# The last sums of a recommender kernel: all turns behind the second layer, and the last bias through TensorE

### What does this kernel compute?

```python
x = (emb - bn_mean) * rsqrt(bn_var + eps) * bn_weight + bn_bias
V0 = x.reshape(B, 40, 8)
A = relu(relu(V0.mean(-1) @ se_w1.T) @ se_w2.T)
Vse = V0 * A[:, :, None]
# for all 780 pairs i < j of fields: (V @ w_bl)[i] * V[j]
p = concatenate([bilinear_all(Vse, w_bl), bilinear_all(V0, w_bl)], axis=1)
h = relu(p.reshape(B, -1) @ d_w1.T + d_b1)     # 12480 -> 1024
h = relu(h @ d_w2.T + d_b2)                    # 1024 -> 512
out = sigmoid(h @ d_w3.T + d_b3)               # 512 -> 1
```

### What does the change do?

The bias of the last 256 columns is no longer added by VectorE. Its rounded part and its remainder are put into rows 0 and 32 of a tile of zeros (`b2_parts`), at the 86th tile, and a matmul of ones with that tile opens the accumulation of the last half. All turns move behind the second layer; each takes the column of both batch tiles at once, so the result is two rows of 128, which the sigmoid and the output DMA take as they are. GpSimd sets the ones and zeros ahead of its weight loads.

```diff
-    y_row = sb("y_row", [1, NB])
+    y_row = sb("y_row", [BTILES, P])
...
+            nc.gpsimd.memset(ones[:].bitcast(f32), 1.0).then_inc(b2_cleared, 1)
+            nc.gpsimd.memset(b2_parts[:].bitcast(f32), 0.0).then_inc(b2_cleared, 1)
...
+                if n == B2_STEP:
+                    act.wait_ge(tail_in, 64)
+                    act.wait_ge(b2_cleared, 2)
+                    for row, dst in ((0, b2_parts), (LOW_ROW, b2_round)):
+                        nc.scalar.activation(dst[row:row + 1, :], b2s[row:row + 1, HID2 - HID2 // PARTS:], ACT.Copy).then_inc(b2_hi, 1)
...
-            nc.scalar.activation(y_row[:], y_bank[0:1, 0:NB], ACT.Sigmoid, bias=b3s[0:1, :]).then_inc(y_ready, 1)
+            nc.scalar.activation(y_row[:], y_bank[0:BTILES, 0:P], ACT.Sigmoid, bias=b3s[0:BTILES, :]).then_inc(y_ready, 1)
...
+                if n == B2_STEP + 1:
+                    dve.wait_ge(b2_hi, 2)
+                    row = slice(LOW_ROW, LOW_ROW + 1)
+                    nc.vector.tensor_tensor(b2_parts[row, :], b2s[row, HID2 - HID2 // PARTS:], b2_round[row, :].bitcast(f32),
+                                            ALU.subtract).then_inc(b2_lo, 1)
...
-                    nc.vector.tensor_tensor(row, h2_bank(bt, part)[:, cols], b2s[:, cols], ALU.add).then_inc(h2_biased, 1)
-                    dve.wait_ge(h2_biased, at + 1)
-                    nc.vector.scalar_tensor_tensor(row, row, 0.0, w3s[:, cols], ALU.max, ALU.mult,
+                    total = h2_bank(bt, part)[:, cols]
+                    if not last_columns(bt, part):
+                        nc.vector.tensor_tensor(row, total, b2s[:, cols], ALU.add).then_inc(h2_biased, 1)
+                        dve.wait_ge(h2_biased, at + 1)
+                        total = row
+                    nc.vector.scalar_tensor_tensor(row, total, 0.0, w3s[:, cols], ALU.max, ALU.mult,
...
-            def turn_sum(bt, part):
-                pe.wait_ge(y_sum, PARTS * bt + part + 1)
-                return nc.tensor.matmul(y_bank[0:1, bt * P:(bt + 1) * P], y[:, bt, part:part + 1], ident[:],
-                                        start=part == 0, stop=part == PARTS - 1)
+            def turn_sum(part):
+                pe.wait_ge(y_sum, PARTS * (BTILES - 1) + part + 1)
+                return nc.tensor.matmul(y_bank[0:BTILES, 0:P], y[:, :, part], ident[:], start=part == 0, stop=part == PARTS - 1)
...
+                if last_columns(1, part):
+                    pe.wait_ge(b2_lo, 1)
+                    nc.tensor.matmul(h2_bank(1, part)[:, cols], ones[:], b2_parts[:], start=True, stop=False)
                 for half in range(HALVES):
                     last = layer2(1, half, part, cols)
                 last.then_inc(h2_psum, 1)
-                for earlier in range(PARTS if part == 0 else 1):
-                    turn_sum(part, earlier)
-            turn_sum(1, PARTS - 1).then_inc(y_turned, 1)
+            for part in range(PARTS):
+                last = turn_sum(part)
+            last.then_inc(y_turned, 1)
```

More of the change, by code:

```diff
@@ L28 @@
 PARTS = 2
+LOW_ROW = 32
+B2_STEP = 86
 BLOCKS = [(0, 1), (2, 3), (4, 4), (1, 3), (3, 2)]
@@ L166, in build @@
     y = sb("y", [P, BTILES, PARTS])
-    y_row = sb("y_row", [1, NB])
+    y_row = sb("y_row", [BTILES, P])
+    ones = sb("ones", [P, P], f32r)
+    b2_parts = sb("b2_parts", [P, HID2 // PARTS], f32r)
+    b2_round = sb("b2_round", [P, HID2 // PARTS], f32r)
     warm = sb("warm", [1, 2])
@@ L188, in build, with last_columns @@
     y_bank = h1_bank(0, 1)
+    def last_columns(bt, part):
+        return bt == BTILES - 1 and part == PARTS - 1
     def h2_row(bt):
@@ L213, in build @@
     out_done = sem("out_done")
+    b2_cleared, b2_hi, b2_lo = sem("b2_cleared"), sem("b2_hi"), sem("b2_lo")
     crosses = {}
@@ L367, in _ @@
             sp.wait_ge(y_ready, 1)
-            sp.dma_start(out.rearrange("b p o -> o (b p)"), y_row[:]).then_inc(out_done, 16)
+            sp.dma_start(out.rearrange("b p o -> b (p o)"), y_row[:]).then_inc(out_done, 16)
             sp.wait_ge(out_done, 16)
@@ L701, in layer2 @@
                     dst = h2_bank(bt, part)[:, cols]
-                    nc.tensor.matmul(dst, hi, w2hi[:, k, cols], start=k == 0, stop=False)
+                    nc.tensor.matmul(dst, hi, w2hi[:, k, cols], start=k == 0 and not last_columns(bt, part), stop=False)
                     nc.tensor.matmul(dst, hi, w2lo[:, k, cols], start=False, stop=False)
```

### Where does the old version spend its time?

The page is one execution under the profiler, slowest core; times in us unless marked ns, Lnnn a source line. Parts: engine busy times, 40 slices in busy tenths (PEclk is TensorE's granted clock), DMA queues, the critical chain, the costliest instruction groups (busy, mean ns, idle before and its releaser), DMA issues.

```text
span 299.3 us, 5168 instructions; the slowest of 8 cores (295.5 to 299.3 us)
## 1 busy us (share of the span) xinstructions
PE 290.6 (97%) x1291; PEld 236.2 (79%) x1291; DVE 207.7 (69%) x351; ACT 148.4 (50%) x223; POOL 51.5 (17%) x101
## 2 busy tenths in 40 slices
PE   4899999999999999999999999999999999999995
PEld 1668787888888888888888888888888888888884
DVE  2865959966776677667767667666799876664542
ACT  2566626655445544554455544555777545552110
POOL 1221212222212221222122221122122211100000
PEclk9999999999999999999999999999999999999999
DMA  6589999999999999999989996958855665500000
GB/s 156 172 257 270 340 301 250 314 289 282 264 299 305 293 277 299 306 269 322 294 244 284 288 296 192 277 192 235 256 183 184 203 209 182 180 0 0 0 3 0
DMA packets 30544, 67.09 MB, mean 224 GB/s; under 512 B 4910, under 2 KB 16308, under 8 KB 30516
## 3 DMA queue, kind: packets, MB, share of 16 engines
q0 software_dynamic: 13968, 50.86, 54.9%
q1 hardware_dynamic: 16404, 15.64, 20.5%
q10 hardware_dynamic: 144, 0.26, 0.4%
HBM read 55.34 MB, written 0.00 MB: 185 GB/s over the span
## 4 chain that ended last, share of the span: by engine, by line
PE 84%; DMA 9%; SPq 3%; DVE 1%; issue 1%; ACT 0%; DVEq 0%; ACTq 0%
PE bank L671 26%; PE bank L674 26%; PE bank L668 26%; DMA t_twice<-t_tab 4%; DMA left<-t_twice 4%; SPq L300 3%; DMA head<-head_rows 2%; PE bank L702 1%; PE bank L704 1%; PE bank L703 1%; PE bank L714 1%; SPq L280 1%; PE bank L693 1%; DVE wlo L496 0%; PE bank L709 0%
## 5 line engine op out<-in xcount | busy, mean ns | idle before, releaser
L496 DVE TENSOR_TENSOR wlo<-wraw,whi 128x1024 fp32r<-128x1024 f32 x98 | 119.9, 1224 | 63.3 <-ACT whi L392 63.2
L392 ACT ACTIVATE whi<-wraw 128x1024 fp32r<-128x1024 f32 x98 | 103.8, 1059 | 106.9 <-PE bank L674 99.2
L671 PE MATMUL bank<-wlo,phi 128*128 128x512 f32 x380 | 117.2, 390 | 0.5 <-DVE wlo L496 0.5
L668 PE MATMUL bank<-whi,phi 128*128 128x512 f32 x380 | 117.2, 390 | 0.1
L674 PE MATMUL bank<-whi,plo 128*128 128x512 f32 x380 | 117.1, 389 | 0.0
L380 POOL DMA_DIRECT2D wraw<-w x97 | 51.3, 529 | 206.2 <-DVE wlo L496 197.3
L671 PEld LDWEIGHTS bank<-wlo,phi 128*128 128x128 f32 x380 | 71.1, 188 | 16.1 <-issue 1.5
L668 PEld LDWEIGHTS bank<-whi,phi 128*128 128x128 f32 x380 | 71.1, 188 | 15.6 <-issue 0.9
L674 PEld LDWEIGHTS bank<-whi,plo 128*128 128x128 f32 x380 | 71.3, 188 | 14.8
L400 ACT ACTIVATE phi<-praw 128x256 fp32r<-128x256 f32 x97 | 39.1, 403 | 10.9 <-DVE praw L492 10.9
L504 DVE TENSOR_TENSOR plo<-praw,phi 128x256 fp32r<-128x256 f32 x97 | 40.5, 418 | 0.2 <-DVE praw L492 0.2
(11 more groups left out here) (69 smaller groups left out, 78.3 us busy)
## 6 DMA issues: line engine op xcount, KB each, us to landing
wraw<-w POOLq DMA_DIRECT2D x97, 512.0 KB, 7.4
left<-t_twice SPq DMA_DIRECT2D x26, 128.0 KB, 6.2
w2raw<-w SPq DMA_DIRECT2D x8, 256.0 KB, 13.3
left<-t_twice SPq DMA_DIRECT2D x26, 64.0 KB, 5.9
t_twice<-t_tab SPq DMA_DIRECT2D x8, 128.0 KB, 8.7
within<-t_tab SPq DMA_DIRECT2D x10, 56.0 KB
within<-v_tab SPq DMA_DIRECT2D x10, 56.0 KB
wraw<-w SPq DMA_DIRECT2D x1, 512.0 KB, 5.9
```

The costliest lines, as they stand in the source:

```text
L392: nc.scalar.activation(whi[:, n % W_RING, :], wraw[:, n % W_RAW, :], ACT.Copy).then_inc(w_hi, 1)
L496: nc.vector.tensor_tensor(wlo[:, n % W_RING, :], wraw[:, n % W_RAW, :], whi[:, n % W_RING, :].bitcast(f32), ALU.subtract).then_inc(w_lo, 1)
L668: nc.tensor.matmul(h1_bank(bt, h), whole, w[0][h], start=False, stop=False)
L671: nc.tensor.matmul(h1_bank(bt, h), whole, w[1][h], start=False, stop=False)
```

### How long did it take before?

| | before |
|---|---|
| time, median of 3 runs | 300.28 us (299.83 to 320.54) |
| profiled execution | 300.91 us |
| its span, slowest core | 299.3 us (cores: 295.5 to 299.3) |
| TensorE matmul busy | 290.6 us, 97% |
| VectorE busy | 207.7 us, 69% |
| ScalarE busy | 148.4 us, 50% |
| GpSimd busy | 51.5 us, 17% |

### What was predicted before the run?

The prediction took TensorE to bound the kernel nearly to its end, with only the tail changing. Savings of 0.6 + 0.53 + 0.1 = 1.2 us would turn 300.28 into 299.1 us, range 298.3 to 300.1.

### Did it help?

New time over old: 0.9956, so close to no change.

The changed kernel took 299.25 us (median of 14 runs, lowest 298.29), against the 300.28 us of before. The ratio is 0.9956, with a 95% interval from 0.9941 to 0.9972, which on 300.28 us is 1.3 us less (0.8 to 1.8). Of the 14 runs of each kernel that were timed together, four after (318.24 to 319.38 us) and eight before (304.39 to 320.54 us, which put the median of its 14 at 312.09) were in a slower state that both kernels fall into; the ratio leaves these out, and the medians of the rest are 298.91 us after and 300.26 us before.

The account below looks back on a forecast made before the run.

Parts of the forecast that it names:

- The turns between the halves of the last columns: In the tail on TensorE: these four instructions cost 0.72 us beyond plain spacing; with the bias matmul instead, net 0.6 saved.
- The matmul of ones: In the tail on TensorE: the bias matmul takes the place of the turns and costs one spacing, 0.12 us.
- The addition at the end: After the last matmul: with the bias already in PSUM, the multiply-and-sum starts where the addition did, 0.53 us less.
- The sigmoid: At the end: over 2x128 instead of 1x256 it has half the elements per lane, saving an estimated 0.1 of 0.47 us.
- What stays: At the end: one turn stays exposed as before, and the output DMA should land as before.
- The preparation: Before the tail: rounding and subtracting the bias, about 0.47 + 0.47 + 0.42 us, falls where ScalarE and VectorE have slack.
- The strongest way to slower: Late bias work delays the weight rounding TensorE needs; all 1.36 us exposed gives 300.5; slower by over 2%: 0.02.
- so the slowest can hide part of it: Across cores: spans differ by up to 3.8 us, so the slowest core can hide part of the 1.2 us saving.

### Why was the prediction right about the time, and where it was too careful?

The main cause of the gain is a shorter tail on every core, the tail being the stretch from the first 256-column matmul of the second batch tile to the end. It fell from 10.30 to 9.07 us in the traces, so by 1.23 us, and the time of the slowest core fell by 1.3 us (0.8 to 1.8). Three savings and one cost make it up, and each shows in the trace of a run that holds only a part of the change. The times of these runs have intervals that overlap, so it is the traces that tell the parts from each other.

- **The turns between the halves of the last columns.** Between the halves two starts of matmuls lie 0.74 us apart where 0.12 is usual, and the next two 0.22; the prediction took the excess, 0.72 us, as the cost of the turns. With only the turns moved behind the layer the stretch from the first to the last matmul took 5.63 us instead of 6.34, so 0.71 us less. They cost nothing where they stand now: three of four run while VectorE adds and sums, and the time from the last matmul to the sigmoid stayed at 1.97 us. That run took 299.48 us, ratio 0.9973.
- **The matmul of ones.** It was put at one spacing, 0.12 us, and with the last bias moved into that matmul, and turns, sigmoid and output as before, the same stretch grew from 6.34 to 6.46 us, so the term was right.
- **The addition at the end.** VectorE no longer adds the bias there, and the prediction read 0.53 us from the starts of the addition and of the multiply-and-sum, 295.73 and 296.26. In the run with the bias in the matmul alone the time from the last matmul to the sigmoid fell from 1.97 to 1.44 us, by 0.53, and it took 299.41 us, ratio 0.9979. The multiply-and-sum pays nothing for reading PSUM directly: it takes 0.42 to 0.43 us from either memory, and the last turn starts 0.58 us after it before (296.26 to 296.84) and after (293.78 to 294.36). The Trainium skill, page "VectorE: DVE Perf Modes", section on the TRN2 errata, lists a source in PSUM as 62 cycles of 0.96 GHz longer than one in SBUF, which would be an estimate of 0.06 us. The rows here do not show it, and the measurement decides.
- **The sigmoid.** The estimate of 0.1 us for half the elements per lane came from no row of the kernel before. In the run with the turns moved and the result laid in two rows of 128, and the bias left on VectorE, the sigmoid took 0.36 us instead of 0.47, so 0.11: a good guess.
- **What stays.** The last turn still stands exposed, 0.47 us from its start to the sigmoid's, and from its issue to the end of the span the output takes 1.44 us (1.45 before), both as predicted.
- **The preparation.** Rounding and splitting the bias ahead of its matmul was said to lie in slack, and it does. The kernel before with that preparation four times over took 299.88 us, ratio 0.9993 (0.9975 to 1.0012), and TensorE was busy for all 22.00 us of the stretch in which all of it but the last subtraction lies. The strongest way to slower that the prediction named, all 1.36 us of the preparation exposed at 300.5 us (by its own terms 300.4), did not happen. One preparation measures 0.40 + 0.42 + 0.42 = 1.24 us, not 1.36.

The sum 0.71 - 0.12 + 0.53 + 0.11 is 1.23 us, and the predicted sum was 1.2. Cut the other way, the tail fell by 0.81 us with the turns moved and two rows, and by 0.41 us with the bias in the matmul alone, together 1.22: the parts simply add up.

Every term of the sum came out within 0.01 us. The step that failed stands behind the sum: cores differ by up to 3.8 us in span, "so the slowest can hide part of it". Nothing of the saving was seen to be hidden. All eight tails before lie between 10.24 and 10.34 us and all eight after between 9.05 and 9.14, and the interval of the slowest core's saving, 0.8 to 1.8 us, is centred at 1.3 and holds the whole 1.23. A saving that each core makes in the same stretch at its end cannot be hidden by the spread, because whichever core is last ends earlier by the same amount. The prediction does not say how its range was made, but this sentence is its only ground, short of an exposed preparation, for a time above 299.1 us, and the range went up to 300.1, nearly no gain.

The spread arises ahead of the tail and makes single executions differ. The 2.6 us between the two profiled spans shows it, of which only 1.25 belongs to the tail; the run with the preparation alone showed no gain from ahead of the tail.

### What carries over to other kernels?

Behind the last long stage, cost a serial tail by the starts of neighbouring instructions, not by busy time: a few short instructions that break a stream of matmuls cost the pause they leave (0.71 us here), and an engine that would wait there anyway can take them later for nothing. Work that only the end needs, such as a bias that a matmul can bring along, can be prepared earlier in the slack of engines that wait for TensorE: here that preparation cost nothing that the clock shows, and the matmul 0.12 us in place of 0.53. When all cores make the saving in the same stretch at their end, expect the whole of it, and compare stretches in the trace rather than spans of single executions.

### What was not expected of the hardware?

In the profiled execution of the kernel after, the trace puts five of the eight cores at half the granted clock shortly after the start, at about 10 us, and none in that of the kernel before. The same dip stands in the run that only moved the turns, on four cores, so neither the preparation nor the memsets are needed for it. The stretches of one core of that run:

```profile
core 4: us, PE busy (x) PEld busy (x) DVE busy (x) ACT busy (x) POOL busy (x), PEclk, DMA share, GB/s
8.00:10.00 2.00, 1.66 (x5) 1.08 (x6) 1.54 (x6) 0.10 (x1) 0.00 (x0) 0.76 0.71 266
10.00:12.00 2.00, 2.00 (x6) 1.62 (x5) 2.00 (x4) 1.47 (x4) 0.53 (x1) 0.50 0.29 96
12.00:14.00 2.00, 2.00 (x9) 1.58 (x9) 2.00 (x5) 1.53 (x3) 1.07 (x2) 0.88 0.74 240
```

0.50 is the lower of the two levels, 1.2 GHz. It looks like a loss that came with the change, and it is not one. The mean clock of a core with the dip is 0.989 to 0.994 in these two executions, and each of the 31 executions of the kernel before that were timed beside the experiments has at least one core at 0.994 or below. And where the trace shows no dip the same matmuls were mostly as slow. On the core above they read (min/median/max in ns, then first and last start in us):

```profile
L636 PE MATMUL bank<-whi,phi x4: 628/628/980, 9.6 to 11.2; 128*128 128x512 f32 x4
```

On the slowest core of the profiled execution of before, whose clock is shown as 1.00, the same stretch, the same matmuls and a later group of the same shape read:

```profile
core 3: us, PE busy (x) PEld busy (x) DVE busy (x) ACT busy (x) POOL busy (x), PEclk, DMA share, GB/s
10.00:12.00 2.00, 2.00 (x6) 1.24 (x5) 1.83 (x5) 0.62 (x2) 0.53 (x1) 1.00 0.29 74
```

```profile
L636 PE MATMUL bank<-whi,phi x4: 628/628/764, 10.5 to 11.9; 128*128 128x512 f32 x4
...
L636 PE MATMUL bank<-wlo,phi x4: 390/396/397, 13.9 to 14.6; 128*128 128x512 f32 x4
```

These matmuls take 0.63 us at a shown clock of 0.50 and 0.63 us at a shown 1.00, and 0.39 to 0.40 us a little later. All eight cores of the kernel before have them at a median of 0.63 us; in the kernel after only core 3 has 0.40. So the clock that the trace shows at the start can't be taken at its word here, and the lengths of the matmuls have to be read beside it. Ahead of all this TensorE waits for the first normalized block, 1.45 to 2.95 us on the cores with a dip and 1.48 to 3.20 us on those without, so the length of that wait does not tell them apart, and what does is open. At the tail the dip shows no cost: in the kernel after the five cores with it reached the tail at 286.12 to 286.93 us, the other three at 286.86 to 287.65.

Both kernels with the bias in the matmul also start the first multiply-and-sum later: 0.88 us after the start of its addition in the kernel after (287.92 and 288.80), where the kernel before has 0.53 (289.27 and 289.80). It lies off the path, and its cause was not looked for.
